# A state-space layer and a ternary feed-forward layer: the head reordered, x laid out by partition and loaded in halves over two DMA queues

**Trace summary.** The page is one execution under the profiler, slowest core; times in us unless marked ns, Lnnn a source line. Parts: engine busy times, 40 slices in busy tenths (PEclk is TensorE's granted clock), DMA queues, the critical chain, the costliest instruction groups (busy, mean ns, idle before and its releaser), DMA issues.

```text
span 194.9 us, 2651 instructions; the slowest of 8 cores (190.3 to 194.9 us)
## 1 busy us (share of the span) xinstructions
PE 184.2 (95%) x966; PEld 105.7 (54%) x966; DVE 128.7 (66%) x326; ACT 77.8 (40%) x126; POOL 29.8 (15%) x79
## 2 busy tenths in 40 slices
PE   7699999999999999999999999999999999999940
PEld 7368687655455674454444666644444444444830
DVE  1533889998299766965997455746889733242781
ACT  3108367875998251141465444822122121232200
POOL 3512352006000014610000000003220000000160
PEclk9856999999999999999999999999999999999997
DMA  5799999997000000000000000000100000000011
GB/s 131 194 313 262 252 336 328 318 346 274 5 0 3 0 0 0 2 0 3 0 0 0 0 3 0 0 0 0 57 27 27 2 0 3 0 0 0 0 59 61
DMA packets 4627, 14.65 MB, mean 75 GB/s; under 512 B 769, under 2 KB 2818, under 8 KB 3202
## 3 DMA queue, kind: packets, MB, share of 16 engines
q1 hardware_dynamic: 4610, 14.44, 23.7%
HBM read 13.39 MB, written 1.05 MB: 74 GB/s over the span
## 4 chain that ended last, share of the span: by engine, by line
PE 87%; DVE 5%; DMA 2%; POOL 2%; issue 1%; POOLq 0%; SPq 0%
PE ffn L377 31%; PE ffn L378 31%; PE ffn L405 2%; DMA x_io<-x_dram 2%; PE attn L377 2%; PE attn L393 2%; PE attn L385 2%; PE attn L476 2%; PE attn L477 2%; DVE stats L697 2%; PE down L476 2%; PE down L477 2%; PE down L378 2%; PE down L377 2%; PE attn L378 2%; PE down L393 2%
## 5 line engine op out<-in xcount | busy, mean ns | idle before, releaser
L377 PE MATMUL ffn<-h_op,w_f 128*128 128x512 f16 x224 | 84.9, 379 | 0.0
L378 PE MATMUL ffn<-h_op,w_f 128*128 128x512 f16 x224 | 84.9, 379 | 0.0
L632 ACT ACTIVATE full<-ffn,mix_scale 128x512 f32<-128x512 f32 x28 | 19.3, 688 | 70.6 <-PE ffn L378 70.6
L807 DVE TENSOR_SCALAR h_op<-full 128x512 f16<-128x512 f32 x32 | 13.6, 425 | 35.7 <-ACT full L632 35.5
L378 PEld LDWEIGHTS ffn<-h_op,w_f 128*128 128x128 f16 x224 | 21.9, 98 | 26.1
L377 PEld LDWEIGHTS ffn<-h_op,w_f 128*128 128x128 f16 x224 | 21.9, 98 | 25.9
L714 DVE SCALAR_TENSOR_TENSOR h_op<-full,h_op 128x512 f16<-128x512 f32 (+1 forms) x56 | 34.3, 612 | 1.3
L338 POOL TENSOR_TENSOR var_plus<-mean_var,eps 128x1 f32<-128x1 f32 x32 | 7.4, 231 | 156.9 <-DVE mean_var L699 156.6
L378 PE MATMUL ffn<-x_op,w_f 128*128 128x256 f16 (+1 forms) x96 | 26.4, 308 | 0.0
L377 PE MATMUL ffn<-x_op,w_f 128*128 128x256 f16 (+1 forms) x96 | 26.4, 308 | 0.0
L341 POOL TENSOR_TENSOR rstd<-var_plus,minus_half 128x1 f32<-128x1 f32 x32 | 19.8, 617 | 2.5
(11 more groups left out here) (90 smaller groups left out, 203.2 us busy)
## 6 DMA issues: line engine op xcount, KB each, us to landing
w_f<-w_dram SPq DMA_DIRECT2D x5, 1024.0 KB, 25.1
h_op<-w_dram SPq DMA_DIRECT2D x4, 1024.0 KB, 12.4
w_spare<-w_dram SPq DMA_DIRECT2D x2, 1024.0 KB, 23.4
x_io<-x_dram SPq DMA_DIRECT2D x8, 128.0 KB, 13.8
out_dram<-x_io SPq DMA_DIRECT2D x8, 128.0 KB, 2.0
bw_sb<-bw_dram SPq DMA_DIRECT2D x2, 256.0 KB, 4.9
rows_sb<-rows_dram SPq DMA_DIRECT2D x1, 256.0 KB, 15.9
b_row<-rows_dram SPq DMA_DIRECT2D x1, 1.0 KB
```

Of the source, the lines that this page charges most:

```text
L377: pe.matmul(bank, w, hi(op)[:, k, cols], start=start, stop=False)
L378: return pe.matmul(bank, w, lo(op)[:, k, cols], start=False, stop=stop)
L632: act.activation(full[n % UNIT_BUFS][:, :], mix_bank(t, n)[:, :], ACT.Gelu, scale=mix_scale[:, layer, c:c + 1]).then_inc(gelu_done, 1)
L807: dve.tensor_scalar(hi(op)[part], full[n % UNIT_BUFS][:, :], 2.0 ** power, None, ALU.mult).then_inc(g_hi, 1)
```

**Old kernel.**

| what | value |
|---|---|
| time, median of 3 runs (193.69 to 196.37) | 193.83 us |
| span of the profiled execution, slowest core (core 4) | 194.9 us |
| spans of all 8 cores | 190.3 to 194.9 us |
| TensorE busy, share of the span | 95% |
| VectorE / ScalarE / GpSimd | 66% / 40% / 15% |
| read from HBM | 13.39 MB |

**Task.**

```
x = x + LN(ssm(LN(x)))       x: 16 x 512 x 256, LN over the last axis, no gain or bias
x = x + LN(ffn(LN(x)))

ssm(x): u = x @ B.T                   256 -> 256
        h[l] = A * h[l-1] + u[l]      a scan over the 512 positions, A per channel
        y = h @ W.T + b
ffn(x): h = silu(x @ w1.T * s1) * (x @ w2.T * s2)     256 -> 1024, weights in {-1, 0, 1}
        h = gelu(h @ h1.T * s), h = gelu(h @ h2.T * s)     1024 -> 1024, twice
        y = h @ w3.T * s3                                  1024 -> 256
```

**Patch.** x comes to the kernel laid out by partition, so that a half (two blocks) is one transfer with 2 KB in a row for each partition; t0's x is two transfers in place of four. The matrix B, the bias row, A's column and the scales are issued by ScalarE's queue, the rest stays on SyncE's. TensorE makes the bias products first, then all transposes, the drive of the first half, its readout, the drive of the second half. The readout of a half goes channel by channel, each as soon as its scan is done; for the second half both blocks are released together. VectorE takes the statistics of all four blocks before it normalises the first, and GpSimd handles two blocks at a time. The banks that hold y are others (blocks 2 and 3 share one), the warm-up products are 8, 2 and 4 in place of 10 and 4, and the first scan of the second half stands ahead of the first normalisation of the second layer norm.

```diff
@@ -229,11 +229,13 @@
 
             if t.par:
                 return ffn[2 * (i % 2)][:, :], ffn[2 * (i % 2) + 1][:, :]
-            return ffn[i % 4][:, 0:HL], ffn[i % 4][:, HL:L]
+            return ffn[(i + 2) % 4][:, 0:HL], ffn[(i + 2) % 4][:, HL:L]
 
         def y_bank(t, j):
             h, n = divmod(j, J // 2)
-            return ((attn, down)[n][h] if t.par else (ffn[0], ffn[1], ffn[2], down[0])[j])[:, 0:D]
+            if t.par:
+                return (attn, down)[n][h][:, 0:D]
+            return down[0][:, n * D:(n + 1) * D] if h else ffn[n][:, 0:D]
 
         def mix_bank(t, n):
             return side[n] if t.par == 0 and n < HEAD_MIXES else ffn[n % 4]
...
@@ -250,7 +252,7 @@
         UP_CHECKS = {11: 0, 12: 1}
         MIX_CHECKS = ({3: 2, 4: 3, 11: 4, 12: 5, 13: 6, 14: 7}, {4: 8, 5: 9, 6: 10})
 
-        WARM = (10, 4)
+        WARM = (8, 2, 4)
 
         def both_passes(eng, one_pass):
 
...
@@ -263,9 +265,9 @@
 
         @block.sync
         def _(sp):
-            def load_x(t, j):
-                sp.dma_start(x_io[t.par][:, j, :], x[t.par].rearrange("(j p) d -> j p d", p=P)[j]) \
-                    .then_inc(x_loaded[t.par][j], 16)
+            def load_x(t, h):
+                js = slice(h * J // 2, (h + 1) * J // 2)
+                sp.dma_start(x_io[t.par][:, js, :], x[t.par][:, js, :]).then_inc(x_loaded[t.par][h], 16)
 
             def store(t, j):
                 sp.wait_ge(out_ready, block_no(t, j))
...
@@ -279,18 +281,12 @@
                 t0, t1 = Tile(exact, 0), Tile(exact, 1)
                 if exact:
                     for t in (t0, t1):
-                        for j in range(J):
-                            load_x(t, j)
+                        for h in range(2):
+                            load_x(t, h)
                     sp.dma_start(w_f32[:, :], w_all[:, :]).then_inc(w_exact, 16)
                 else:
                     load_x(t0, 0)
                     load_x(t0, 1)
-                    sp.dma_start(bw_sb[:, 0, :, :], bw[:, 0, :, :]).then_inc(b_loaded, 16)
-                    sp.dma_start(b_row[:, :], rows[0:D].unsqueeze(0)).then_inc(b_row_loaded, 16)
-                    load_x(t0, 2)
-                    load_x(t0, 3)
-                    sp.dma_start(a_sb[:, :], a_cols).then_inc(a_loaded, 16)
-                    sp.dma_start(s_sb[:, :, :], s_cols).then_inc(scales_loaded, 16)
                     sp.dma_start(bw_sb[:, 1, :, :], bw[:, 1, :, :]).then_inc(w_out_loaded, 16)
                     load_w(0)
                     load_w(1)
...
@@ -336,15 +332,25 @@
                 no = block_no(t, j)
                 pool.wait_ge(var_done[kind], no)
                 pool.tensor_tensor(var_plus[:, kind, j:j + 1], mean_var[:, kind, j, 1:2],
-                                   eps[:, :], ALU.add).then_inc(var_eps[kind], 1)
+                                   eps[:, 0:1], ALU.add).then_inc(var_eps[kind], 1)
                 pool.wait_ge(var_eps[kind], no)
                 pool.tensor_tensor(rstd[:, kind, j:j + 1], var_plus[:, kind, j:j + 1],
-                                   minus_half[:, :], ALU.pow).then_inc(rstd_done[kind], 1)
+                                   minus_half[:, 0:1], ALU.pow).then_inc(rstd_done[kind], 1)
+
+            def rstd_of_half(kind, t, h):
+                js = slice(h * J // 2, (h + 1) * J // 2)
+                last = block_no(t, js.stop - 1)
+                pool.wait_ge(var_done[kind], last)
+                pool.tensor_tensor(var_plus[:, kind, js], mean_var[:, kind, js, 1],
+                                   eps[:, :], ALU.add).then_inc(var_eps[kind], 2)
+                pool.wait_ge(var_eps[kind], last)
+                pool.tensor_tensor(rstd[:, kind, js], var_plus[:, kind, js],
+                                   minus_half[:, :], ALU.pow).then_inc(rstd_done[kind], 2)
 
             def one_pass(exact):
                 t0, t1 = Tile(exact, 0), Tile(exact, 1)
-                for j in range(J):
-                    rstd_of(0, t0, j)
+                for h in range(2):
+                    rstd_of_half(0, t0, h)
                 if not exact:
                     make_consts()
 
...
@@ -394,9 +400,9 @@
                                        xT[:, k, half_cols(h)], start=(k == 0), stop=(k == KD - 1))
                     mm.then_inc(drive_done, 1)
 
-                def bias(j):
-
-                    pe.matmul(y_bank(t0, j), ones_row[:, :], b_row[:, :], start=True, stop=False)
+                def bias(bank, n):
+
+                    pe.matmul(bank[:, 0:n * D], ones_row[:, :], b_row[:, 0:n, :], start=True, stop=False)
 
                 def readout(t, j):
 
...
@@ -406,6 +412,16 @@
                                        start=(k == 0 and t.par == 1), stop=(k == KD - 1))
                     mm.then_inc(readout_done, 1)
 
+                def readout_half(t, h):
+
+                    for k in range(KD):
+                        pe.wait_ge(state_ready, KD * (half_no(t, h) - 1) + k + 1)
+                        for j in blocks_of(h):
+                            mm = pe.matmul(y_bank(t, j), state[:, k, j * P:(j + 1) * P], bw_sb[:, 1, k, :],
+                                           start=False, stop=(k == KD - 1 and (h == 0 or j == J - 1)))
+                            if k == KD - 1:
+                                mm.then_inc(readout_done, 1)
+
                 def up(t, i):
                     if t.par == 0:
                         if i % KH == 0:
...
@@ -413,9 +429,9 @@
                         if i >= 4:
 
                             pe.wait_ge(h0_done, up_no(t, i - 4))
-                        elif i < 3:
-
-                            pe.wait_ge(mid_ready, block_no(t, i))
+                        elif i >= 2:
+
+                            pe.wait_ge(mid_ready, block_no(t, i - 2))
                     else:
                         if i == 0:
                             pe.wait_ge(x_split, half_no(t, 1))
...
@@ -482,6 +498,11 @@
                 def keep_warm(n):
 
                     for _ in range(n):
+                        pe.matmul(down[1][:, 0:P], warm[:, :], warm[:, :], start=True, stop=True)
+
+                def keep_warm_more(n):
+
+                    for _ in range(n):
                         pe.matmul(ffn[3][:, 0:P], warm[:, :], warm[:, :], start=True, stop=True)
 
 
...
@@ -491,28 +512,27 @@
                     pe.wait_ge(warm_made, 1)
                     keep_warm(WARM[0])
                     pe.wait_ge(ident_made, 3)
+                    pe.wait_ge(b_row_loaded, 32)
+                for j in range(J // 2):
+                    bias(ffn[j], 1)
+                if not exact:
+                    keep_warm(WARM[1])
                 turn(t0, 0, turn1_done, ln1_out)
-                if not exact:
-                    pe.wait_ge(b_row_loaded, 16)
-                bias(0)
+                turn(t0, 1, turn1_done, ln1_out)
                 if not exact:
                     pe.wait_ge(b_loaded, 16)
                 for c in range(KD):
                     drive(t0, 0, c)
-                bias(1)
-                turn(t0, 1, turn1_done, ln1_out)
                 if not exact:
                     pe.wait_ge(w_out_loaded, 16)
-                readout(t0, 0)
-                readout(t0, 1)
+                readout_half(t0, 0)
                 for c in range(KD):
                     drive(t0, 1, c)
-                bias(2)
-                bias(3)
-                keep_warm(WARM[1])
+                bias(down[0], 2)
+                if not exact:
+                    keep_warm_more(WARM[2])
                 turn(t0, 0, turn2_done, ln2_out)
-                readout(t0, 2)
-                readout(t0, 3)
+                readout_half(t0, 1)
 
 
                 if not exact:
...
@@ -640,6 +660,11 @@
                                    bias=y_shift[:, t.par, j:j + 1]).then_inc(mid_settled, 1)
 
                 if not exact:
+                    act.dma_start(bw_sb[:, 0, :, :], bw[:, 0, :, :]).then_inc(b_loaded, 16)
+                    for n in range(2):
+                        act.dma_start(b_row[:, n, :], rows[0:D].unsqueeze(0)).then_inc(b_row_loaded, 16)
+                    act.dma_start(a_sb[:, :], a_cols).then_inc(a_loaded, 16)
+                    act.dma_start(s_sb[:, :, :], s_cols).then_inc(scales_loaded, 16)
                     act.wait_ge(pool_step, 3)
                 load_table(ACT.Silu)
                 for h in range(2):
...
@@ -741,7 +766,7 @@
                     return proj[:, j, :] if t.par else y_bank(t, j)
 
                 def y_stage(t, j):
-                    dve.wait_ge(readout_done, block_no(t, j))
+                    dve.wait_ge(readout_done, block_no(t, j) if t.par or j < J // 2 else J * t.n + J)
                     if t.par:
                         dve.tensor_tensor(proj[:, j, :], y_bank(t, j), rows_sb[:, 0, :], ALU.add).then_inc(y_ready, 1)
                         dve.wait_ge(y_ready, J * exact + j + 1)
...
@@ -837,14 +862,10 @@
                 if not exact:
```

(18 more changed lines are left out.)

**After the run.** Slower: a run takes 1.7% more time than it did.

The changed kernel is slower: median 197.44 us of 6 runs (195.84 to 198.00) against 194.0 us (193.41 to 196.53), a ratio of 1.0172, 95% interval 1.0138 to 1.0206. The profiled execution took 195.9 us, and its longest span is 194.1 us.

A forecast was written before the change was run, and what follows sets the result against it. The head bounds the kernel: how early TensorE's second-half transposes run. 193.83 less 3.95 (clock holds on every core) less 1 (earlier weights) gives 188.9; put at 189.2 us as one core may lose a little, range 187.6 to 192.3.

The forecast's parts named there:

- The slowest core of the profile stands for the kernel; if its clock held, 3.95 us would come back.: Second-half transposes in the head: core 4, its TensorE clock at 0.50 between 8 and 16 us, runs 3.95 us behind core 2.
- The clock holds on every core.: TensorE in the head: bias products fill the wait for x, so no core's clock falls; called likeliest, giving 188.9 us.
- x comes in two transfers: Loading of x at the start: listed among the change's gains, with no size of its own.
- The weights come about 2.5 us earlier.: Third weight piece, ending core 2's head: six fewer issues of about 0.43 us ahead; 1 of 2.5 us counted.
- VectorE's four statistics before the first normalisation cost two more of 0.6 us.: VectorE in the head, a cost: no block is normalised before all four have statistics, two more of 0.6 us each.
- the 2 us that the reordering was to gain: Fallback case if some core's clock still falls: only the reordering is gained, some 2 us, giving 191.8 us.
- the last readout waits for both scan channels: Second-half readout: with the extra statistics, puts VectorE's chain about 0.9 us later against the `up` products (an estimate).
- The strongest way to a slower kernel: Bias row behind B's 256 KB on the second queue: TensorE waits, transposes begin 1.5 us later, clock down, 195.3 us.

**Why the prediction was wrong.**

The forecast was 189.2 us (187.6 to 192.3), faster; measured were 197.44 us, 1.7% slower.

**Main cause.** TensorE's first real products come later and at about half their rate: the first drive (the product of the first half with B) starts at 9.9 to 11.5 us in place of 7.0 to 9.5 us and takes 1.75 to 2.05 us on all eight cores, where it took 1.10 or 1.11 us on six. Two parts of the change do this, and each costs over 1% alone. The larger, taken alone, is the second queue together with x in halves. With B, the bias row and the small columns on ScalarE's queue, B's 256 KB travel beside x and not behind it, and x reaches VectorE at 4.7 to 6.6 us in place of 2.8 to 3.4 us. With these transfers alone in the kernel before, TensorE stood idle for 1.5 to 3.2 us between its warm-up and its first transposes, its first drives took 2.04 to 2.08 us on all cores, and the kernel 1.0210 times its time (1.0162 to 1.0259); with the second queue alone it took 1.0123 (1.0040 to 1.0206), with x in halves alone 1.0027 (0.9972 to 1.0081). With 16 warm-up products in place of 10, the 1.0210 fell to 1.0091 (1.0040 to 1.0142), and five of the eight cores made their first drive in 1.10 us again. So more than half of the loss came back with TensorE's rate, while x was as late as before (4.6 to 6.5 us).

**A second cause in the order.** The change made the first warm-up 8 products in place of 10 and put the bias products behind it. With the new order alone, all transfers as before (1.0112, 1.0065 to 1.0159), the 8 took 3.78 us on seven cores and the two bias products behind them 2.04 to 2.07 us on six of eight cores; with 14 warm-up products the bias products took 1.12 to 1.13 us on all eight and the kernel 1.0016 times its time before (0.9967 to 1.0064). The two causes slow the same first products; that this is why they don't add up is argued and not shown.

**A third, smaller one: the small transfers.** On ScalarE's queue beside x in halves, the 16 KB of scales landed 9.8 to 13.1 us after their issue, before 3.8 to 4.9 us. In the changed kernel they begin the chain that ended last on cores 1 and 3. In the transfers with 16 warm-up products three cores at full rate, whose chain begins with the scales or A's column, had spans of 194.2 to 194.5 us; the two at full rate whose chain begins with x had 190.8 and 191.0 us, as the best cores before. So late x cost those two no time that shows; what was left was TensorE's rate on three cores and the small transfers on three.

Step by step:

- *The slowest core of the profile stands for the kernel; if its clock held, 3.95 us would come back.* This step failed first. The execution profiled before had a span of 194.9 us on core 4, but the timed runs take 1.8 us more than their longest span, so it was not the median of 193.83 us. By that the median execution had a longest span of about 192.0 us, 1.5 us above core 2 (190.5 us), so at most some 1.5 of the 3.95 us could come back (an estimate).
- *The clock holds on every core.* The costliest failure. The first drive took 1.10 or 1.11 us on six of eight cores before and 1.75 to 2.05 us on all eight after. The forecast took the filling of the idle time for granted and didn't ask when x would come or at which rate the shorter warm-up would end.
- *x comes in two transfers* was counted as a gain. Halves alone brought none, and the second queue, which the forecast considered for the bias row only, delayed x itself. The page "DMA: Bandwidth & Descriptors" of the Trainium skill, section "Issuing engines are not separate DMA queues", says that transfers started from different engines run on the same DMA engines and interleave, so that a second issuer saves issue time only. By that, the runs agree: 128 KB of x at 4.30 us with B beside it, 256 KB at 3.57 us with B behind it; and of the first, all 128 packets of B had moved on the second queue by 4.3 us, and none of the weights'.
- *The weights come about 2.5 us earlier.* They were issued 2.67 us earlier (2.11 for 4.78 us) and came 1.8 us earlier on the mean: ScalarE's first cast starts at 10.5 to 13.7 us on the eight cores in place of 12.7 to 15.3 us. It brought nothing here: on core 2 before, ScalarE waited 1.33 us for the third piece ahead of the first `up` step's result, and on core 3 after not at all, as the second layer norm came later than the piece.
- *VectorE's four statistics before the first normalisation cost two more of 0.6 us.* The price ahead of the first drive was larger, and it was paid back behind it. With the new order alone and 14 warm-up products, all at full rate, the first normalisation comes at 7.1 to 8.0 us (4.4 to 6.2 before) and the first drive at 10.0 us on the mean, 2.1 us later than before; from there to the last transposes of the second half it takes 17.4 us, 2.1 us less. So the 2 us that the reordering was to gain were gained behind the first drive and lost ahead of it. Putting VectorE's order and the early drive back made the changed kernel no better (1.0246). That the last readout waits for both scan channels, 0.9 us in the forecast, was not tried alone.
- *The strongest way to a slower kernel, TensorE's wait for the bias row (195.3 us).* The wait is there, 0.2 to 1.9 us on the eight cores, and it begins the chain that ended last on four of them; but without it and with the bias products behind the drive the kernel took 197.61 us against 197.44 us, as TensorE then waited 1.7 to 3.7 us for x. The right rival was the same queue, one transfer earlier: B, beside x.

What stays open: the new order with all transfers back on one queue and a long warm-up equals the kernel before, but the whole change with a long warm-up was not run, nor the bias row and the small columns back on SyncE's queue alone. In the changed kernel B's 256 KB had moved before x's first half landed on all eight cores, but on the three where that half came after 6.2 us the first packets of the weights started at 4.9 to 5.1 us, so there they may have a share in it.

**What to carry to other kernels.**

Keep on one queue, in the order of need, what the first instructions wait for; here a second queue took bandwidth from the transfer that was needed first, and the issue time that it saved was worth nothing while the engines waited for data. When a change moves the first use of TensorE or shortens the dummy work ahead of it, read the rate from the length of products of one shape before and after, not from the granted clock alone. Before a gain is read from the slowest core of one profile, check that this execution is a typical one: add to its longest span what the timed runs take more than theirs, and compare with the median.

**What the hardware showed that was not expected.**

The granted clock of the profile and the length of the products don't agree in the head. Windows of core 3 of the changed kernel (busy time of each engine, then granted clock, share of DMA and GB/s):

```profile
8.00:12.00 4.00, 4.00 (x15) 3.51 (x16) 0.91 (x3) 1.20 (x2) 0.70 (x1) 1.00 0.84 243
12.00:16.00 4.00, 4.00 (x17) 3.06 (x16) 2.03 (x5) 2.00 (x2) 0.43 (x2) 1.00 1.00 340
```

The column says 1.00, 2.4 GHz, while the drive at 10.66 us takes 2.05 us, as long as the one of core 4 before (2.07 us at 8.69 us) in a stretch with 0.50, 1.2 GHz. Core 3's earlier products had been slow too: 3.78 us for the 8 warm-ups, 2.04 us for the two bias products. On core 1, whose bias products were fast (1.10 us), the fall is in the column: 0.60 in 8 to 12 us, with a first drive of 1.91 us. The mean clock of a core (0.991 on core 3) therefore hides these stretches.

In these runs the number of warm-up products decided the rate of what follows, and the first ones were the slow ones: in the changed order eight took 3.78 us on core 0, and fourteen, 1.75 times as many, took 5.74 us, 1.52 times as long, with the bias products behind them at 1.13 in place of 2.04 us. The page "TensorE: Matmul & The Clock Gate" of the Trainium skill, section "What's actually happening", says that the throttled state is the default and that activity releases it; by that, the traces agree.

Small transfers on the second queue came late in the changed kernel. Core 3:

```profile
2.46 0.45 ACTq L667 DMA_DIRECT2D s_sb<-s_dram  x1
15.53 0.24 POOL L325 TENSOR_SCALAR silu_scale<-s_sb 128x8 f32<-128x8 f32 x1 [6.79 <-DMA s_sb<-s_dram]
```

The scales, 16 KB, land 13.0 us after their issue, where they took 4.7 us on core 3 before, and hold back GpSimd and so the second layer norm: on this core they, and not x, begin the chain that ended last. With the transfers alone and 16 warm-up products, A's column (1 KB, 10.8 us from issue to landing) held the first scan of core 1 for 2.29 us. It is not the second queue by itself: with x in four blocks beside it, the scales landed 4.5 to 6.4 us after their issue and nothing waited for them; with x in halves on one queue they took 3.5 to 6.4 us. Only with both did they take 8.4 to 13.7 us. Why is open.
